# Softmax of the second attention: from transposed exponentials to two score passes

**Trace summary.** One profiled execution on the slowest core, in us unless ns is written; L12 is line 12 of the kernel. 1 busy time (PEld: TensorE's weight loads), 2 busy tenths in 40 slices (PEclk: granted clock), 3 DMA queues, 4 the chain that ended last, 5 costly groups with the idle time before them and its releaser, 6 DMA issues. The chain is left out here.

```text
span 2411.7 us, 49686 instructions
## 1 busy us (share of the span) xinstructions
PE 2033.6 (84%) x14348; PEld 1309.2 (54%) x14348; DVE 1645.7 (68%) x4787; ACT 1534.9 (64%) x3427; POOL 795.2 (33%) x806
## 2 busy tenths in 40 slices
PE   8488887877395699999999999999999999769886
PEld 6255655656273355555555555555555555446553
DVE  6377788787212478878787778787778787533266
ACT  3355555654142588888888888888888888522221
POOL 4567788787201202211222022112211210100166
PEclk9689889899697799999999999999999999879999
DMA  2331010100263202210221022112211220044332
GB/s 73 112 140 36 32 34 32 35 26 30 101 218 115 66 30 71 71 46 28 72 72 47 27 72 71 37 37 72 70 38 38 71 61 8 11 158 164 119 97 87
DMA packets 83432, 164.19 MB, mean 68 GB/s; under 512 B 11428, under 2 KB 39076, under 8 KB 80884
## 3 DMA queue, kind: packets, MB, share of 16 engines
q1 hardware_dynamic: 73844, 142.35, 18.9%
q0 software_dynamic: 8192, 16.79, 2.3%
q10 hardware_dynamic: 1152, 2.10, 0.2%
HBM read 110.23 MB, written 58.31 MB: 70 GB/s over the span
## 5 line engine op out<-in xcount | busy, mean ns | idle before, releaser
L1610 DVE CUSTOM_DVE_ANT_0 c_sums<-c_s,bias 128x512 f32<-128x512 f32 x1024 | 671.8, 686 | 182.7 <-PE c_s L1348 141.9
L1498 ACT ACTIVATE c_sums<-c_sums,c_low 128x512 f32<-128x512 f32 x1024 | 735.3, 743 | 39.1 <-DVE c_low L1610 28.0
L1357 PE MATMUL c_turned<-ident,c_sums 128*128 128x128 f32 x4096 | 636.0, 278 | 29.5 <-ACT c_pT L1205 27.8
L1357 PEld LDWEIGHTS c_turned<-ident,c_sums 128*128 128x128 f32 x4096 | 499.7, 143 | 181.0 <-ACT c_pT L1205 91.6
L1205 ACT COPY c_pT<-c_turned 128x512 f32<-128x512 f32 x768 | 454.7, 592 | 130.7 <-PE c_turned L1357 129.4
L1348 PE MATMUL c_s<-c_kst,c_qst 72*128 72x512 bf16 x1024 | 400.1, 392 | 45.2 <-DMA c_qst<-parts_d 27.3
L1370 PE MATMUL c_o<-c_pT,c_vst 128*32 128x256 f32 x4096 | 328.7, 393 | 0.7 <-ACT c_pT L1205 0.7
L1297 POOL TENSOR_TENSOR c_rstd<-c_ve,minus_half 128x4 f32<-128x4 f32 x32 | 32.9, 1027 | 638.6 <-DVE c_ve L122 638.6
L1205 DVE COPY c_pT<-c_turned 128x512 f32<-128x512 f32 x256 | 176.5, 690 | 87.6 <-PE c_turned L1357 85.3
L1348 PEld LDWEIGHTS c_s<-c_kst,c_qst 72*128 72x128 bf16 x1024 | 102.6, 100 | 231.9 <-issue 120.9
L505 ACT ACTIVATE v<-a_bank,gain 128x64 f32<-128x64 f32 x768 | 165.8, 343 | 62.2 <-DVE vp L718 62.1
(11 more groups left out here) (252 smaller groups left out, 2795.2 us busy)
## 6 DMA issues: line engine op xcount, KB each, us to landing
c_kst<-parts_d SPq DMA_DIRECT2D x48, 384.0 KB
c_qst<-parts_d SPq DMA_DIRECT2D x48, 384.0 KB
parts_d<-c_parts SPq DMA_DIRECT2D x32, 384.0 KB, 2.5
d_w<-in_wd SPq DMA_DIRECT2D x24, 384.0 KB, 3.2
b_w<-in_wb SPq DMA_DIRECT2D x24, 321.0 KB, 3.4
bias_d<-line_d SPq DMA_DIRECT2D x16, 448.0 KB
bias<-bias_d SPq DMA_DIRECT2D x1, 7168.0 KB, 21.5
b_x<-xs_d SPq DMA_DIRECT2D x24, 256.0 KB, 2.7
```

Of the source, the lines that this page charges most:

```text
L1357: mm = nc.tensor.transpose(pT_ps[n % 2][:, c, :], sums[n % BUFS][:, c * P:(c + 1) * P], keep.ident[:])
L1498: nc.scalar.activation(sums[b][:], sums[b][:], ACT.Exp, bias=low[b][:], scale=-1.0).then_inc(sem("exp_done"), 1)
L1610: v.tensor_tensor_reduce(sums[n % BUFS][:], s_ps[n % BANKS][:], bias, 1.0, 3.0e38, ALU.add, ALU.min, low[n % BUFS][:]).then_inc(sem("low_r ...
```

**Starting point.**

- time, median of 3 runs: 2414.91 us (2413.07 to 2421.46)
- the profiled execution: time, span: 2413.5 us, 2411.7 us
- TensorE matmul busy: 2033.6 us (84%)
- VectorE busy: 1645.7 us (68%)
- ScalarE busy: 1534.9 us (64%)
- GpSimd busy: 795.2 us (33%)
- transposes of exponentials on TensorE, 4096: 636.0 us
- scores on TensorE, 1024: 400.1 us
- value products on TensorE, 4096 passes: 328.7 us
- mean granted TensorE clock: 0.933 of full speed

**Task.**

```python
logits = jnp.einsum('bihd,bjhd->bhij', q, k) * scale + pos_bias[None]
attn = jax.nn.softmax(logits, axis=-1)
out = jnp.einsum('bhij,bjhd->bihd', attn, v).reshape(B, S, D)
return jnp.einsum('bsd,ed->bse', out, Wout)
```

**Modification.** The scores are computed twice. The first pass keeps queries on the partitions; VectorE adds the bias and keeps only the row maximum. Sixteen columns of maxima (one group of four heads) are turned by one transpose, split into two bf16 parts, and sent through DRAM into two further rows of the stacked queries, against rows of -1 in the stacked keys. The second pass computes key-major tiles over 74 rows, so that the maximum is already subtracted, and adds the bias with four products per tile: a reversing 32 by 32 identity, three times stacked, against a Toeplitz window of the bias line in three bf16 parts. ScalarE takes the exponential from PSUM straight into the operand of the value products; the transposes and the copies are gone. The first pass leads the second by 32 tiles. Stacked queries and keys have one buffer instead of two, loaded by groups of four heads. Score banks: three for each pass, instead of four and two turned ones. The bodies handle two tiles a step, 32 steps (p) a batch.

```diff
-    LEAD = 6
-    DVE_LEAD = 5
-    ACT_LEAD = 2
-    BANKS = 4
-    BUFS = 8
-    DVE_TILES = (4, 5)
+    TILES = G * T
+    SLOTS = ALL // 2
+    PER = TILES // 2
+    LEAD = 2 * PER
+    BANKS = 3
...
 (SyncE)
+                def tops(s, j):
+                    sp.wait_ge(sem("m_ready"), group_of(s, j) + 1)
+                    sp.dma_start(io["tops_d"].rearrange("a i p -> i a p"), mT[:]).then_inc(sem("m_out"), 16)
+                    sp.wait_ge(sem("m_out"), 16 * group_of(s, j) + 16)
+                    apart(sp, sem("sp_passed"))
+                    sp.dma_start(qst[ROWS_QK:ROWS_ALL, G * j:G * j + G, :].rearrange("r h n -> r (h n)"),
+                                 io["tops_d"].rearrange("a i p -> a (i p)")).then_inc(sem(f"m_in{j}"), 16)
...
 (TensorE)
                 def scores(s, n):
-                    need(pe, sem("low_ready"), k - BANKS + 1)
-                    h, t = tile(n)
-                    nc.tensor.matmul(s_ps[n % BANKS][:], qst[s.par][:, h, t * P:(t + 1) * P], kst[s.par][:, h, :],
+                    j, t, i = unit(n)
+                    if n % TILES == 0:
+                        pe.wait_ge(sem(f"stack_in{j}"), STACK * s.b + STACK)
+                    need(pe, sem("top_ready"), freed(s, n))
+                    h = G * j + i
+                    nc.tensor.matmul(s_ps[bank_of(n)][:], qst[0:ROWS_QK, h, t * P:(t + 1) * P], kst[0:ROWS_QK, h, :],
                                      start=True, stop=True).then_inc(sem("s_ps"), 1)
-                def turn(s, n):
-                    pe.wait_ge(sem("exp_done"), ALL * s.b + n + 1)
-                    name, count = copied(s, n - 2) if n >= 2 else copied(s.back(), n - 2 + ALL)
-                    need(pe, sem(name), count)
-                    for c in range(T):
-                        mm = nc.tensor.transpose(pT_ps[n % 2][:, c, :], sums[n % BUFS][:, c * P:(c + 1) * P], keep.ident[:])
-                    mm.then_inc(sem("turned"), 1)
+                def below(s, n):
+                    j, c, i = unit(n)
+                    if n % TILES == 0:
+                        pe.wait_ge(sem(f"m_in{j}"), 16 * s.b + 16)
+                    need(pe, sem("exp_done"), freed(s, n))
+                    h = G * j + i
+                    nc.tensor.matmul(u_ps[bank_of(n)][:], kst[:, h, c * P:(c + 1) * P], qst[:, h, :],
+                                     start=True, stop=False, skip_group_check=True)
+                def biased(s, n):
+                    j, c, i = unit(n)
+                    for k in range(P // ARRAY):
+                        u = P - ARRAY - ARRAY * k
+                        mm = nc.tensor.matmul(u_ps[bank_of(n)][ARRAY * k:ARRAY * (k + 1), :].rearrange("k (t q) -> k t q", t=T), pick[:],
+                                              line[:, G * j + i, T - 1 - c:DELTA - c, u:u + P], start=False, stop=True,
+                                              skip_group_check=True)
+                    mm.then_inc(sem("u_ps"), 1)
...
+                def body(s, on):
+                    for p in range(SLOTS):
+                        u = 2 * (p + LEAD)
+                        if u < ALL:
+                            scores(s, u)
+                            scores(s, u + 1)
+                        elif on.nxt:
+                            scores(s.ahead(), u - ALL)
+                            scores(s.ahead(), u - ALL + 1)
+                        below(s, 2 * p)
+                        below(s, 2 * p + 1)
+                        biased(s, 2 * p)
+                        biased(s, 2 * p + 1)
+                        if p >= 2:
+                            values(s, (p - 2) // 2, p % 2)
+                        elif on.tail:
+                            values(s.back(), SETS - 1, p)
+                        others(s, p, on)
...
 (ScalarE)
                 def exps(s, n):
-                    act.wait_ge(sem("low_ready"), ALL * s.b + n + 1)
-                    b = n % BUFS
-                    nc.scalar.activation(sums[b][:], sums[b][:], ACT.Exp, bias=low[b][:], scale=-1.0).then_inc(sem("exp_done"), 1)
+                    act.wait_ge(sem("u_ps"), ALL * s.b + n + 1)
+                    if n % G == 0:
+                        need(act, sem("pv_done"), SETS * s.b + n // G - 1)
+                    nc.scalar.activation(pT[n // G % 2][:, n % G, :], u_ps[bank_of(n)][:], ACT.Exp).then_inc(sem("exp_done"), 1)
...
 (VectorE)
-                def biased(s, n):
-                    need(dve, sem("turned"), k - BUFS + 1)
-                    v.tensor_tensor_reduce(sums[n % BUFS][:], s_ps[n % BANKS][:], bias, 1.0, 3.0e38, ALU.add, ALU.min, low[n % BUFS][:]
-                                           ).then_inc(sem("low_ready"), 1)
+                def tops(s, n):
+                    j, t, i = unit(n)
+                    if n % TILES == 0:
+                        need(dve, sem("m_ps"), group_of(s, j) - 1)
+                    dve.wait_ge(sem("s_ps"), ALL * s.b + n + 1)
+                    need(dve, sem("top_ready"), ALL * s.b + n - 1)
+                    v.tensor_tensor_reduce(sums[n % 2][:], s_ps[bank_of(n)][:], bias, 1.0, -3.0e38, ALU.add, ALU.max,
+                                           top_s[j % 2][:, k:k + 1]).then_inc(sem("top_ready"), 1)
```

More of the change, by code:

```diff
@@ L1200, in copy, with unit @@
[L1200 to L1210, removed]
+        def unit(n):
+            j, n = n // TILES, n % TILES
+            return j, n // G, n % G
@@ L1212, in bodies, with bank_of, freed, group_of @@
+        def bank_of(n):
+            return 1 if n == ALL - 1 else n % BANKS
+        def freed(s, n):
+            last = {0: -4, 1: -1, 2: -2, ALL - 1: ALL - 3}
+            return ALL * s.b + last.get(n, n - BANKS) + 1
+        def group_of(s, j):
+            return GROUPS * s.b + j
+        class Flags:
+            def __init__(self, tail, nxt, front):
+                self.tail, self.nxt, self.front = tail, nxt, front
         def bodies(eng, body, own=None, per=0):
-            body(at(0), tail=False)
@@ L1215, in bodies @@
-            with eng.Fori(0, NB // 2 - 1) as i:
+            for k in range(3):
+                body(at(k), Flags(k > 0, True, True))
+            with eng.Fori(0, (NB - 6) // 2) as i:
                 if own:
                     own.enter(i, per)
-                for s in steps(i, 2):
-                    body(s.back())
+                for s in steps(i, 4):
+                    body(s.back(), Flags(True, True, True))
             if own:
-                own.leave(NB // 2 - 1)
-            body(at(NB - 1), front=False)
+                own.leave((NB - 6) // 2)
@@ L1234, in load, with put_parts @@
                                  ).then_inc(sem("x1_in"), 16)
-                def stack(s):
+                def put_parts(s):
+                    for j in range(GROUPS):
+                        need(sp, sem(f"stack_in{j}"), STACK * (s.b - 1))
+                        apart(sp, sem("sp_passed"))
                     for w in range(2):
@@ L1257, in store @@
                                  ).then_inc(sem("x3_out"), 16)
[L1259 to L1264, removed]
-                        store(s.back())
+                def body(s, on):
+                    if not isinstance(s.b, int) or s.b > 0:
+                        stack(s, 3)
+                    if on.front:
+                        load(s.ahead().ahead())
+                    tops(s, 1)
+                    if on.nxt:
+                        put_parts(s.ahead())
+                        stack(s.ahead(), 0)
+                    tops(s, 2)
+                    if on.tail:
+                        store(s.back())
+                    if on.nxt:
+                        stack(s.ahead(), 1)
+                    tops(s, 3)
+                    if on.nxt:
+                        stack(s.ahead(), 2)
+                        tops(s.ahead(), 0)
@@ L1271, in _ @@
[L1271 to L1276, removed]
+                sp.wait_ge(sem("ones_ready"), 1)
+                put_parts(at(0))
+                for j in range(GROUPS):
+                    stack(at(0), j)
+                sp.wait_ge(sem("line_split"), 1)
+                sp.dma_start(io["lparts_d"].rearrange("a p n -> p a n"), lparts[:]).then_inc(sem("line_out"), 16)
@@ L1277, in _ @@
+                sp.wait_ge(sem("line_out"), 16)
+                apart(sp, sem("sp_passed"))
+                for a in range(PARTS):
+                    src = bass.AP(io["lparts_d"].tensor, a * LINE, [[1, ARRAY], [UPAD, H * DELTA], [1, WIN]])
+                    sp.dma_start(line[a * ARRAY:(a + 1) * ARRAY].rearrange("r h d n -> r (h d) n"), src).then_inc(sem("line_in"), 16)
+                tops(at(0), 0)
+                bodies(sp, body)
                 store(at(NB - 1))
@@ L1305, in scatter, with split_line, body @@
                             in_=xs[:, t, :], in_offset=None).then_inc(sem("scat"), 16)
[L1307 to L1314, removed]
+                def split_line():
+                    pool.wait_ge(sem("whole_in"), 32)
```

(190 more changed lines are left out.)

218 lines of the change are left out of this document (112 added, 106 removed).

**Effect.** The edit cost 5.7% of the run time.

The changed kernel takes 2574.29 us, the median of ten runs (2531.32 to 2610.93); the kernel before takes 2413.63 us beside it (2405.49 to 2421.46). The ratio is 1.0572, with a 95% interval of 1.0518 to 1.0626: slower, by 5 to 6%. The runs of the changed kernel scatter more than those of the kernel before, and with them their mean granted clock (the clock that TensorE was given, as a share of 2.4 GHz), 0.853 to 0.889.

What follows compares the result with a forecast made beforehand. TensorE was taken to pace the stage without being full. About 77 us a batch saves 60 us over sixteen, against some 15 us lost at the start: 2370 us, range 2290 to 2455; faster 0.60, same 0.08, slower 0.32.

Steps and rivals of the forecast that it cites:

- TensorE's own work: TensorE per tile: transposes (0.53 us) go, key-major score (0.23) and four bias products (0.25 to 0.285) come; 1 to 3 us less a batch.
- the reading that the bias products run side by side: TensorE's four bias products per tile, each writing its own 32 partitions: 0.25 to 0.285 us together, not 0.92 one after another.
- The batch: Whole batch of 64 tiles: 80.9 us before, about 77 us after as waits for copies shrink; 60 us off sixteen.
- The stalls: New TensorE waits where VectorE's norm and routing bursts hold back three score banks, or front and tail wait for ScalarE.
- the strongest way to the other side: In-order queue makes VectorE's bursts and bank handovers stalls: 82 us a batch, longer start, about 2450 us; slower overall 0.32.
- The step that failed: TensorE's sum per tile, from starts of products in the kernel before: 1.045 us before, 1.00 to 1.03 after.
- The start: Before the first exponential, 32 score tiles pass VectorE at 0.69 us each: 22 us, some 15 not won back.

**Why the prediction was wrong.**

Forecast were 2370 us; measured were 2574.29.

The main cause is TensorE's clock. In the changed kernel it stands at 1.2 instead of 2.4 GHz for 297 us of the stage, against 27.5 us before. Two things do that. The larger is that the new score and bias products use 72 to 96 of the 128 rows: with them the clock falls after waits of only 0.5 to 1.3 us too (eight of 23 falls, 137 of the 297 us), and in eleven of the falls it stays down for 14 to 41 us, although TensorE has hardly a gap. The other is a new wait, which lets TensorE idle 3.6 us in most batches. With the wait taken out alone the kernel took 2464.7 us (the kernel before 2403.1 us beside it); with the products padded by zeros to 126 and 128 rows alone, at the same columns and counts, 2472.6 us and 72 us at half clock; with both 2391.7 us and 20 us at half clock, and the kernel before took 2410.4 us beside it. Between the profiled executions the two give back 177 us of span, more than the 153 us that the change had lost. An estimate agrees: 277 us less at half clock are worth 138 us, and TensorE's waits for VectorE fall from 66.6 to 28.4 us, together 176 us.

Step by step:

- TensorE's own work. The forecast gave two tiles 2.0 us and four bias products 0.25 to 0.285. Measured at full clock were 1.95 and 0.22. That step was right, and so was the reading that the bias products run side by side as the value products do.
- The batch. The forecast of "about 77 us a batch" is what the kernel takes once the clock holds: 77.2 us in the run with both repairs. It was a judgement of what the waits would take, not a sum of rows, so the close agreement is in part luck. Without the repairs a batch took 88.3 us, and 15 batches of 11.3 us more are 170 of the 204 us by which the forecast missed.
- The stalls. The forecast named VectorE's bursts that hold back three score banks. That was the right place, and the strongest way to the other side (2450 us) was built on it. It left out the wait that would matter most: VectorE's wait for a power of GpSimd that stands behind four scatter issues (3.86 us in the batch shown, 47.7 us in 13 times). The order could have been read from the two programs: the kernel before has this power first in GpSimd's list, the changed one has it behind the scatters, which took 980 ns each.
- The step that failed: the sum took every duration at the full clock, and the price of a stall as the stall. TensorE's waits for VectorE fell by 44 us when the power was moved, and the span by 104. The kernel before showed a clock of 0.97 to 0.99 in this stage, and the forecast took it over to another mix of products without asking what held it up. In the kernel before, a stall of 7.1 us put into every batch cost the stall and about 2.5 us more. Its transposes use the full height of the array, and the change removes them; that they are what brings its clock back is inferred from the padded runs and was not tested alone.
- The start. The forecast gave 22 us for 32 tiles ahead, 15 of them not won back. The first exponential came 41 us later. The 32 tiles took VectorE the 20 us from 800.2 to 820.0, as forecast; the larger part is a load that the sum did not hold. The timeline shows the first step waiting for the table of bias windows, which was issued at 816.5 us:

```profile
816.52 13.87 SPq L1300 DMA_DIRECT2D c_line<-lparts_d  x3
...
843.20 1.03 PE L1382 MATMUL c_s<-c_kst,c_qst 72*128 72x512 bf16 x2 [24.35 <-DMA c_line<-lparts_d]
```

The Trainium skill, in "TensorE: Matmul & The Clock Gate", section "HAM oscillation — how this bites in real kernels", tells of a kernel that waits between bursts of products and starts each burst at the low clock. The trace agrees: the clock is at half after the 3.57 us of idle time. The Trainium skill says on the same page, in "What's actually happening", that "the default state is throttled, and activity releases the throttle". Here the measurement says more: TensorE was busy in every one of the 16 us from 1420 to 1436 and the clock did not rise; with taller products in the same places every fall was over after 3 to 7 us.

What stays open: why height matters. The padding rows multiply by zero, and both operands were not varied apart, so the runs show that in this kernel the number of rows used decides, and not through what in the array. Nor is it shown why some falls after short waits last 3.4 us and others 41.

**What to carry to other kernels.**

When a change swaps one kind of product for another, ask what the clock will do with the new kind after a stall, and not only what it costs at full speed: look for the stretches at half clock in the windows and see which products run in them. Here a step of two tiles took 1.95 us at the full clock with 72 to 96 rows and with 126 to 128, so padding with zero rows was nearly free (some 7 us more at the start) and kept the clock up. And in an in-order queue, put the small work that another engine waits for ahead of the long issues that nobody waits for.

**What the runs showed of the hardware.**

- A stream of products over 72, 74 and 96 rows and of fp32 value products of 32 columns stayed at 1.2 GHz for 14 to 41 us in eleven of 23 falls, ten of them with less than 1 us of gaps; with the rows padded to 126 and 128 each of 17 falls was over after 3 to 7 us.
- With the short rows the clock also fell after waits of 0.5 to 1.3 us (eight of 23 falls); with the padded rows and the same waits, up to 1.3 us and 47 in number, it did not fall after one of them.
- Four bias products of 32 columns, into four groups of partitions, took 0.22 us together for 512 columns, as much as one score of 128 columns.
- One product of 128 columns in place of these four did not help the clock: 300 us at half clock against 297; and with the power of GpSimd ahead of the scatters it was worse (1.040 times the kernel before against 1.028). That is not explained.
- The exponential from PSUM without a bias operand took 596 ns, against 743 from SBUF with one.
